# A graph network's first layer: the order of row gathers on GpSimd, and the lag of the softmax merges

### What is the reference?

```python
h = jnp.maximum(_layernorm(x), 0.0)                       # [100000, 32]
x = x + L0(h, edge_index, edge_attr_2, ...)               # 25000 edges
...                                                       

def L0(x, edge_index, pseudo, weight, root_weight, att_weight, bias):
    row, col = edge_index
    basis, widx = _spline_basis(pseudo)
    msg = sum over 4 taps of basis * (x[col] @ weight[widx])
    x_root = x @ root_weight
    alpha = leaky(x_root[row] @ att_weight[:32] + msg @ att_weight[32:])
    amax = segment_max(alpha, row)
    ex = exp(alpha - amax[row])
    denom = segment_sum(ex, row)
    out = segment_sum(msg * (ex / denom[row])[:, None], row)
    return out + x_root + bias
```

### Which lines change?

The x gathers of groups 16 to 48 were issued in the loop 16 groups ahead, 8 in each of the first 33 groups (two at each of four places), and none in the last 16. They are now spread evenly over the four places of the first 43 groups, 264 gathers over 172 places: one or two at each. The lag of the merges rises from 2 groups to 4, and `part` has four buffers instead of two, taken in turn by group.

```diff
-LAG0 = 2
+LAG0 = 4
 LEAD0 = 16
...
-        part = [sb(f"part{u}", [P, G, W]) for u in range(2)]
+        part = [sb(f"part{u}", [P, G, W]) for u in range(LAG0)]
...
+            later = [(g, j) for g in range(LEAD0, NG) for j in range(2 * G)]
+            spread = NG - LAG0 - 2
+            place = [0]
+
+            def ahead(g, k):
+
+                until = min(len(later), len(later) * (4 * g + k + 1) // (4 * spread))
+                for h, j in later[place[0]:until]:
+                    if j == 0:
+                        start_x(h)
+                    gather_x(h, (j,))
+                place[0] = until
+
...
             for g in range(NG):
-                more = g + LEAD0 < NG
-                ahead = lambda a, b: gather_x(g + LEAD0, range(a, b)) if more else None
-                if more:
-                    start_x(g + LEAD0)
                 for n in range(2):
                     wait(pool, state_out[2 * n], 16 * g)
                     wait(pool, state_out[2 * n + 1], 16 * g)
                     pool.nop(nofuse=True)
                     gather_state(g, (2 * n, 2 * n + 1))
-                    ahead(2 * n, 2 * n + 2)
+                    ahead(g, n)
                 for n in range(2):
                     pool.wait_ge(merged, 2 * g + n + 1)
                     pool.nop(nofuse=True)
                     scatter_state(g, (2 * n, 2 * n + 1))
-                    ahead(4 + 2 * n, 6 + 2 * n)
+                    ahead(g, 2 + n)
...
-                    nc.scalar.activation(part[1 - u][:, :, 0:F + 1], psV[:, :, :], ACT.Copy).then_inc(part_ready, 1)
+                    nc.scalar.activation(part[(g - 1) % LAG0][:, :, 0:F + 1], psV[:, :, :], ACT.Copy).then_inc(part_ready, 1)
...
-            def merge(pair, g, v):
-                mine = part[v][:, 2 * pair:2 * pair + 2, :]
+            def merge(pair, g):
+                mine = part[g % LAG0][:, 2 * pair:2 * pair + 2, :]
...
-                    s.done(nc.vector.reduce_max(part[1 - u][:, :, MAX], masked[:, :, :], AX.X))
+                    s.done(nc.vector.reduce_max(part[(g - 1) % LAG0][:, :, MAX], masked[:, :, :], AX.X))
```

More of the change, by code:

```diff
@@ L707, in merge, with merge_end @@
                 nc.vector.tensor_tensor(gaps[:, 1, :], mine[:, :, MAX], n[:, :, MAX], ALU.subtract).then_inc(gaps_ready, 1)
-            def merge_end(pair, g, v):
-                mine = part[v][:, 2 * pair:2 * pair + 2, :]
+            def merge_end(pair, g):
+                mine = part[g % LAG0][:, 2 * pair:2 * pair + 2, :]
                 o, n = old[pair], new[pair]
@@ L743, in body @@
                     s.sync()
-                    s.done(nc.vector.reduce_max(part[1 - u][:, :, MAX], masked[:, :, :], AX.X))
+                    s.done(nc.vector.reduce_max(part[(g - 1) % LAG0][:, :, MAX], masked[:, :, :], AX.X))
                     s.sync()
-                    nc.vector.tensor_tensor(less[:, :], alpha[:, :], part[1 - u][:, :, MAX], ALU.subtract).then_inc(less_ready, 1)
+                    nc.vector.tensor_tensor(less[:, :], alpha[:, :], part[(g - 1) % LAG0][:, :, MAX], ALU.subtract).then_inc(less_ready, 1)
                 if live(g):
@@ L752, in body @@
                 if live(g - LAG0):
-                    merge(0, g - LAG0, u)
+                    merge(0, g - LAG0)
                 if live(g + 1):
@@ L756, in body @@
                 if live(g - LAG0):
-                    merge_end(0, g - LAG0, u)
+                    merge_end(0, g - LAG0)
                 if live(g + 1):
@@ L777, in body @@
                 if live(g - LAG0):
-                    merge(1, g - LAG0, u)
-                    merge_end(1, g - LAG0, u)
+                    merge(1, g - LAG0)
+                    merge_end(1, g - LAG0)
             nc.vector.sem_inc(keys_free, 2)
```

### What did one profiled run look like?

One profiled execution on the slowest core, in us unless ns is written; L12 is line 12 of the kernel. 1 busy time (PEld: TensorE's weight loads), 2 busy tenths in 40 slices (PEclk: granted clock), 3 DMA queues, 4 the chain that ended last, 5 costly groups with the idle time before them and its releaser, 6 DMA issues. The chain is left out here.

```text
span 5149.8 us, 31801 instructions
## 1 busy us (share of the span) xinstructions
PE 1892.9 (37%) x6434; PEld 1279.2 (25%) x6434; DVE 3157.3 (61%) x8218; ACT 1200.5 (23%) x2584; POOL 3717.0 (72%) x3172
## 2 busy tenths in 40 slices
PE   1355666642222222245666563222232222222220
PEld 0133333321111111123333332222222122222210
DVE  3477777865555555556666665656566466656665
ACT  0122322322222222212222222222122122222222
POOL 7577777446777777767777776666666788888864
PEclk7678777875555555556666665555555555555555
DMA  7522222223333333323333333444444344444448
GB/s 304 218 83 81 76 77 85 82 63 100 98 99 99 101 102 100 85 58 62 63 63 63 63 64 86 108 113 108 113 91 95 91 114 96 107 107 96 96 90 318
DMA packets 395775, 530.12 MB, mean 103 GB/s; under 512 B 248521, under 2 KB 281210, under 8 KB 380858
## 3 DMA queue, kind: packets, MB, share of 16 engines
q1 hardware_dynamic: 229370, 431.04, 24.7%
q0 software_dynamic: 166208, 97.04, 14.5%
HBM read 337.20 MB, written 190.62 MB: 102 GB/s over the span
## 5 line engine op out<-in xcount | busy, mean ns | idle before, releaser
L1243 POOL DMA_INDIRECT sums<-e_part,sum_at x392 | 680.8, 1737 | 261.0 <-DMA sums<-e_part,sum_at 147.0
L1377 PE MATMUL e_psB<-e_WB,e_hT 128*128 128x512 f32 x392 | 324.5, 924 | 307.3 <-DVE e_prod L1441 307.3
L1243 POOL DMA_INDIRECT square_sums<-e_part,square_at x196 | 350.6, 1789 | 85.7 <-issue 60.9
L286 PE MATMUL e_psT<-ident,e_h 128*128 128x128 f32 x294 | 106.8, 431 | 817.2 <-ACT e_h L1773 333.5
L585 PE MATMUL e_psX<-e_WB,e_hT 128*128 128x425 f32 x392 | 261.7, 761 | 257.1 <-DVE e_prod L724 233.9
L1218 PE MATMUL e_psV<-e_V,e_same 128*128 128x33 f32 x1176 | 282.4, 353 | 186.7 <-ACT e_part L1935 147.8
L498 POOL DMA_INDIRECT softmax<-e_new,softmax_at x196 | 193.7, 988 | 181.2 <-DVE e_new L716 131.2
L1218 PEld LDWEIGHTS e_psV<-e_V,e_same 128*128 128x128 f32 x1176 | 254.8, 279 | 248.5 <-ACT e_V L1931 163.1
L286 PE MATMUL e_psT<-ident,H 128*128 128x128 f32 x98 | 33.8, 448 | 751.9 <-ACT H L279 751.9
L1759 POOL DMA_INDIRECT e_R<-sums,src_half x196 | 222.1, 1133 | 114.7 <-DVE e_V L1834 54.3
L1908 POOL DMA_INDIRECT e_RD<-sums,node_dst x196 | 244.6, 1248 | 59.7 <-issue 50.0
(11 more groups left out here) (306 smaller groups left out, 7379.9 us busy)
## 6 DMA issues: line engine op xcount, KB each, us to landing
H<-softmax SPq DMA_DIRECT2D x33, 1632.0 KB, 7.1
softmax<-H SPq DMA_DIRECT2D x1, 53312.0 KB, 144.9
e_nA<-maxes SPq DMA_DIRECT2D x33, 1584.0 KB, 7.6
maxes<-zeros SPq DMA_DIRECT2D x49, 1056.0 KB, 6.0
sums<-zeros SPq DMA_DIRECT2D x49, 528.0 KB, 5.1
e_keys<-keyT_src SPq DMA_DIRECT2D x98, 256.0 KB, 3.9
e_keys<-keyT_dst SPq DMA_DIRECT2D x98, 256.0 KB, 3.4
d_S<-square_sums SPq DMA_DIRECT2D x17, 792.0 KB, 8.8
```

What stands on the lines that cost most here:

```text
L286: last = self.nc.tensor.transpose(psT[:, n, :], rows.rearrange("p a f -> p (a f)"), self.M.ident[:, :])
L1243: nc.gpsimd.indirect_dma_start(out=sums, out_offset=rows_at(at, G * g + j), in_=part[g % 2][:, j, :], in_offset=None, compute_op=ALU.add). ...
L1377: nc.tensor.matmul(psB[j % 2][:, :, :].rearrange("p f b -> p (f b)"), hT[:, 0, :], WB2[:, j, :, :].rearrange("p f b -> p (f b)"), start=Tr ...
```

### How long did it take before?

| | us |
|---|---|
| median of three runs | 5148.99 |
| profiled execution: device time | 5151.49 |
| profiled execution: span | 5149.8 |
| GpSimd (POOL) busy, whole span | 3717.0 (72%) |
| VectorE (DVE) busy, whole span | 3157.3 (61%) |
| POOL busy from 211 to 876 us | 504.03 in 516 instructions |
| POOL busy from 876 to 1110 us | 107.59 in 111 instructions |
| DVE busy from 876 to 1110 us | 198.53 in 503 instructions |
| x gather by node_dst: mean of one, idle before the 196 by issue | 1.002, 57.9 |

### What was expected?

The prediction took the ring between GpSimd and VectorE to set the pace: 28.4 + 43 x 19.3 + 17.3 + about 16 + 3 x 11.1 = 925 us against 929.2, 4 less, so 5146 us, range 5126 to 5166.

### Faster or slower?

The kernel needs nearly the same time, 0.18% more.

The changed kernel takes 5159.19 us (median of 20 runs, 5154.89 to 5166.75), the kernel before 5149.69 us beside it (median of 20). The ratio is 1.0018, with a 95% interval of 1.0012 to 1.0025: about 9.5 us slower. The forecast was 5146 us and no measurable change.

The account below looks back on a forecast made before the run.

Parts of the forecast that it names:

- the ring: GpSimd and VectorE driving each other around the merges: 18.6 us with one x gather, 19.9 with two, on average 19.3.
- The late start: Ahead of the first merge: two more VectorE rounds without merges, 14.2 us each, put it 28.4 us later.
- The end: After the edge work: two more groups merge there, at 11.1 us a group and not 17.3.
- 43 groups at 19.3 us: The groups with spread x gathers: each takes 19.3 us on average, with GpSimd and VectorE waiting on each other.
- late arrival: The last group's x gathers may come late and take back some of the 4 us gained; no size given.
- the sum: First to last first-half merge: 925 us after the change against 929.2 before, 4 less.

### Why was the prediction wrong?

**The main cause.** The kernel became slower, 5159.19 us against 5149.69, because the lag of 4 costs more than the spread of the gathers gains: the lag alone measured 16.8 us slower than the kernel before (5165.91 us, ratio 1.0030), the spread alone 7.9 us faster (5141.25 us, ratio 0.9985), and the difference, 8.9 us, is the 9.5 us measured to within the scatter of the runs. The prediction had the lag and the ring, but its sum had two wrong terms: it set the gain and the cost at nearly the same size (4 us faster), and the first layer came out 7.9 us longer.

**What was right.**
- The late start. Two more rounds without merges were to delay the first merge by 28.4 us; it came 27.5 us later (209.16 to 236.66).
- The end. After the edge work (once VectorE has formed the last group's messages and only merges are left) the groups go at 11.1 us each, as forecast: the first-half merges of the last four start at 1107.70, 1118.81, 1130.01 and 1141.14 us. The last five steps from merge to merge take 12.3 us less than before.
- The ring. The spread was to gain little, because the merge of the second half, its scatter, one or two x gathers, and the fetch that the next merge waits for form a ring of 18.6 us with one gather or 19.9 us with two. In the changed kernel's trace 17 of the 20 groups with one gather there take 18.74 us on average and 22 of the 23 with two take 19.91 (the other four are among the steps that failed), and with these gathers moved from behind the second scatter to behind the first, their number unchanged, a group took 18.3 us and the kernel 5105.79 us, 53 us less. That is where most of the spread's gain had gone: from 20.5 us (GpSimd's sixteen issues) it could go no lower than the ring.

The ring holds more than the recorded issues: also the time from the end of a fetch's issue until the merge has its data. In the changed kernel the two fetches ahead of the merge at 333.69 us started at 329.92 and 331.19 us, the second one ended at 332.14, and the merge started 1.55 us after that. By the Trainium skill, "Perfetto Trace Analysis", section "DMA Instruction — SWDGE (GPSIMD)", the profiler ends such an instruction when its descriptors are generated and not when the data has moved. The trace agrees: these 1.55 us lie behind the recorded end of the issue.

**Which steps failed.**
- The term "43 groups at 19.3 us", 830 us. It measured 837.8 us (236.66 to 1074.50), 19.48 each: the mechanism, the ring, was right, and its size 1% too small. Of the 8 us missing, 2 are the last of these groups, which took 21.9 us (1052.62 to 1074.50): its last x gathers come right behind the second scatter, and VectorE stood 4.91 us before reading them, some 2 us more than the ring would have kept it anyway. The prediction named this late arrival but gave it no price. With the gathers spread and a lag of 2 or 3 VectorE comes to these rows later, without such a stop, and the same group took 20.4 and 19.8 us. Three other groups, by the ring a one-gather group each, took 19.5 to 20.4 us instead of 18.7, together 3.3 us; in each the trace shows an issue of GpSimd 0.7 to 1.6 us late with no wait to explain it. The same three took 19.4 to 20.3 us with a lag of 2 and of 3, so this goes with the order of the gathers; its cause stays open. Nearly 3 us more are the ring with one gather, 18.74 us in 20 groups and not 18.6.
- A term that was not in the sum: GpSimd's drain, the instruction with which it ends the layer and behind which all engines go on, 1.86 us before and 6.92 us after. It is 5.1 of the 7.9 us. It goes with the spread and takes away part of its gain; the lag has no share in it: it was 6.92 us with the spread alone and 1.86 us with the lag alone.
- With both terms put in (837.8 for 830, and 5.1 for the drain; the other terms are together about 1 us off the other way) the sum turns from 4 us faster into 7.9 us slower. The direction hung on a difference of large terms, 28 us lost at the start against some 33 us gained later, and an error of 1% in the pace was enough to turn it.

The sum itself has a slip of a microsecond that changes none of this: 5149 less 4 is 5145 us, and the prediction gave 5146.

**What stays open.** Why the drain's length follows the order of the gathers was not found. The median difference exceeds the one at the end of the layer by 1.6 us; the later layers took 3994 to 4005 us in the six profiled kernels with the same code there, which covers it, and nothing here assigns it.

### What carries over to other kernels?

When two engines hand work back and forth, price the ring (producer, hand-over, transfer, consumer, back) beside each engine's total of issues, and put independent work only in places outside it: 66 of the 264 gathers cost 53 us more behind the second scatter than behind the first. A larger lag between a stage and its merge pays only if the merges were waiting for that stage; here they waited for each other (with the gathers spread, 43 groups took 836.4 us with a lag of 2 and 837.8 us with 4), so each round of lag moved the start by 14 us and returned about 6 at the end. Where a forecast is a small difference of large terms, list also what the layer's end waits for.

### What did the runs show of the hardware?

GpSimd's drain at the end of a stage has a length that repeats to a few ns and depends on the order in which the indirect transfers were issued: at the end of the first layer 1859 ns in both kernels with eight gathers in each of the first 33 groups, 6922 ns in all three with the gathers spread over four places, 6432 ns with them spread over three, at the same 784 transfers of the layer and whatever the lag. The other six stages, whose code is the same in all six kernels, end with drains of 46 to 8541 ns, and each of these has the same length in all six to 2 ns. The last scatter's data had landed before the first layer's drain began: in the changed kernel the wait for it was over at 1149.3 us, the drain ran from 1149.5 to 1156.4, and the 16 DMA engines moved nothing meanwhile.
